# Post-norm decoder stack: normalisations moved from VectorE to GpSimd, masked scores in two buffers

**Trace summary.** How to read it: one execution, slowest core, us unless ns; L and a number is a source line. 1 busy time by engine, 2 the same in 40 slices (tenths; PEclk the granted TensorE clock), 3 DMA queues, 4 the chain that set the end, 5 groups by cost and what they waited for, 6 DMA issues and landing times.

```text
span 1653.9 us, 35568 instructions
## 1 busy us (share of the span) xinstructions
PE 1333.9 (81%) x13578; PEld 911.4 (55%) x13578; DVE 1050.6 (64%) x2600; ACT 779.4 (47%) x1431; POOL 671.7 (41%) x1211
## 2 busy tenths in 40 slices
PE   3775778888898888978898888988898988988464
PEld 1453446555665565645565565655665566656342
DVE  3453557466667667676776677776776686666453
ACT  2332445554465444644556445644556446535131
POOL 3423333245434543455333544355244453353531
PEclk9655789999999899998999799989999799999565
DMA  5000000100000000100000000100000000001000
GB/s 134 2 28 22 7 2 14 31 1 2 14 13 20 1 15 8 31 1 2 14 20 19 2 14 13 26 2 1 21 20 12 2 1 12 22 7 25 0 8 7
DMA packets 43289, 24.63 MB, mean 15 GB/s; under 512 B 23408, under 2 KB 42992, under 8 KB 43120
## 3 DMA queue, kind: packets, MB, share of 16 engines
q1 hardware_dynamic: 40704, 21.43, 4.9%
q10 hardware_dynamic: 2416, 0.91, 0.2%
HBM read 20.24 MB, written 2.10 MB: 14 GB/s over the span
## 4 chain that ended last, share of the span: by engine, by line
PE 29%; issue 16%; DVE 14%; POOL 10%; ACT 5%; DVEq 0%; POOLq 0%; ACTq 0%
DVE sc L1192 4%; PE pY L635 4%; PE pR L532 3%; PE pR L486 2%; POOL Pq L1002 2%; ACT P L835 2%; PE pO L545 1%; DVE smax L1202 1%; PE pR L673 1%; PE pA L661 1%; PE pO L554 1%; PE pB L661 1%; POOL split L964 1%; PE pA L662 1%; PE pA L663 1%
## 5 line engine op out<-in xcount | busy, mean ns | idle before, releaser
L835 ACT ACTIVATE P<-pR 120x512 f32<-120x512 f32 (+1 forms) x384 | 208.4, 595 | 270.9 <-PE pR L532 269.7
L1025 POOL TENSOR_TENSOR rstd<-ve,half 128x1 f32<-128x1 f32 x96 | 54.6, 568 | 537.9 <-DVE ve L1279 537.9
L1202 DVE TENSOR_REDUCE smax<-sc 128x8 f32<-128x960 f32 (+1 forms) x192 | 225.0, 1172 | 3.2 <-issue 0.3
L635 PE MATMUL pY<-w,ffn_buf 128*128 128x128 f32 (+1 forms) x1536 | 217.4, 286 | 8.5 <-DVE ffn_buf L1355 6.4
L1192 DVE TENSOR_TENSOR sc<-pR,mask 128x480 f32<-128x480 f32 x256 | 155.6, 649 | 92.6 <-issue 36.3
L635 PEld LDWEIGHTS pY<-w,ffn_buf 128*128 128x128 f32 (+1 forms) x1536 | 191.1, 195 | 18.2 <-issue 9.3
L964 POOL TENSOR_SCALAR split<-qk 128x128 f16<-128x128 f32 (+1 forms) x288 | 89.2, 334 | 221.6 <-ACT vaug L810 141.2
L820 ACT ACTIVATE splitT<-pM 128x1024 f16<-128x1024 f16 x96 | 98.5, 1026 | 79.4 <-PE pM L472 79.2
L1192 DVE TENSOR_TENSOR sc<-pR,causal 128x512 f32<-128x512 f32 x128 | 82.2, 683 | 81.9 <-POOL Pq L1002 45.6
L545 PE MATMUL pO<-P,vaug 120*32 120x128 f32 (+1 forms) x3072 | 118.3, 301 | 9.9 <-ACT P L835 8.6
L545 PEld LDWEIGHTS pO<-P,vaug 120*32 120x32 f32 (+1 forms) x3072 | 88.0, 120 | 52.2 <-issue 34.7
(11 more groups left out here) (260 smaller groups left out, 2982.4 us busy)
## 6 DMA issues: line engine op xcount, KB each, us to landing
mask_twice<-in_mask SPq DMA_DIRECT2D x32, 120.0 KB, 3.0
x0T<-in_xT SPq DMA_DIRECT2D x8, 256.0 KB, 2.9
x<-in_x SPq DMA_DIRECT2D x8, 256.0 KB, 3.3
out<-yout SPq DMA_DIRECT2D x8, 256.0 KB, 2.3
ctxBT<-in_ctxT SPq DMA_DIRECT2D x8, 240.0 KB, 2.8
ctxET<-in_ctxT SPq DMA_DIRECT2D x8, 240.0 KB, 2.7
mask<-in_mask SPq DMA_DIRECT2D x8, 240.0 KB, 3.0
ffn_buf<-in_w SPq DMA_DIRECT2D x1, 1408.0 KB, 7.9
```

The lines of the kernel that those rows point to most:

```text
L635: last = pe.matmul(pY[:, 128 * b:128 * b + 128], Hh[0:m, c % 4, 128 * b:128 * b + 128], w2[0:m, e, q, :], start=(q == 0 and b == 0), stop= ...
L835: act.activation(P[0:mw(st), j, :, :], bank_of("T", k, j)[0:mw(st), :].rearrange("p (g c) -> p g c", g=NQ), ACT.Exp).then_inc(s_exp, 1)
L1202: dve.tensor_reduce(smax[:, u % 2, js, :], sc[:, js, :, 0:mw(st)], AX.X, ALU.max).then_inc(s_max, 1)
```

**Timings so far.**

| what | value |
|---|---|
| time, median of three | 1652.83 us |
| profiled execution: time / span | 1655.71 us / 1653.9 us |
| busy PE / DVE / ACT / POOL | 81% / 64% / 47% / 41% |
| chain that ended last, by engine | PE 29%, issue 16%, DVE 14%, POOL 10%, ACT 5% |
| of it: `sc` L1192 / `Pq` L1002 / `smax` L1202 | 4% / 2% / 1% |
| DVE slot normalisations, L1291, 96 of them | 15.8 + 11.8 + 11.0 = 38.6 us busy |
| DVE group normalisations, L1307, 96 of them | 13.5 + 9.6 + 8.9 = 32.0 us busy |
| mean granted TensorE clock | 0.888 |

**Computes.**

```python
x = _layernorm(x + _L0_attn_ref(x, ...))             # A: 16 heads of 8, causal, plus a linear-attention part
x = _layernorm(x + _L0_xattn_ref(x, ctx_1024, ...))  # B: cross attention, 120 keys
x = _layernorm(x + _L0_ffn_ref(x, ...))              # C: 8 experts of width 352, the top 2 of them used
x = _layernorm(x + _L1_attn_ref(x, ...))             # D: agent attention
x = _layernorm(x + _L1_xattn_ref(x, ctx_1024, ...))  # E: cross attention, 120 keys
x = _layernorm(x + _L1_ffn_ref(x, ...))              # F: float8 product

def _layernorm(x, axis=-1, eps=1e-05):
    m = jnp.mean(x, axis=axis, keepdims=True)
    v = jnp.var(x, axis=axis, keepdims=True)
    return (x - m) / jnp.sqrt(v + eps)
```

```python
att = jax.nn.softmax(scores, axis=-1)
awc = att.reshape(b, H, r, seg, L) * jnp.exp(index_decays)[None, :, None, :, None]
pcs = awc.sum(axis=-2)
```

**Change tried.** The normalisations of all six sublayers move from DVE to POOL, where each follows its reciprocal root directly: `back_norm` takes the place of `back_rstd` and `last_norm`, and POOL's `group_norm` that of `group_rstd` and DVE's `group_norm`. `sc` gets a second buffer, chosen by the parity of the slot, and DVE's waits before it writes `sc` are loosened by one slot. `back_res` now waits for the normalisation of two slots before, which reads the same half of `res`.

```diff
-        sc = sb("sc", [128, NJ, NQ, 128])
+        sc = sb("sc", [128, 2, NJ, NQ, 128])
...
-                pool.tensor_tensor(Pq[0:SEG, b % 2], sc[0:SEG, :, :, 0:SEG],
+                pool.tensor_tensor(Pq[0:SEG, b % 2], sc[0:SEG, u % 2, :, :, 0:SEG],
...
-            def back_rstd(slot):
+            def back_norm(slot):
                 st, b, n, k, u = slot
                 pool.wait_ge(s_ve, k + 1)
                 pool.tensor_tensor(rstd[:, u % 2:u % 2 + 1], ve[:, u % 2:u % 2 + 1], half[:, 0:1], ALU.pow)\
                     .then_inc(s_rstd, 1)
-
-            def group_rstd(s, n):
+                pool.wait_ge(s_rstd, k + 1)
+                if st == "E":
+                    reach(pool, s_fcopy, n)
+                if st == "B":
+
+                    reach(pool, s_acc, (NE + 1) * (n - 1) + 1)
+                    reach(pool, s_gT, n)
+                pool.tensor_scalar(dst_of[st][:, b, :], res[:, u % 2, :], mv[:, u % 2, 0:1], rstd[:, u % 2:u % 2 + 1],
+                                   ALU.subtract, ALU.mult).then_inc(s_ln[st], 1)
+
+            def group_norm(s, n, src, dst):
                 pool.wait_ge(s_gve[s], n + 1)
                 pool.tensor_tensor(grs[s][:], gve[s][:], half[:], ALU.pow).then_inc(s_grs[s], 1)
+                pool.wait_ge(s_grs[s], n + 1)
+                if s == "F":
+                    pool.wait_ge(s_yout_free, 16 * (n + 1))
+                for b in range(NB):
+                    pool.tensor_scalar(dst[:, b, :], src[:, b, :], gmv[s][:, b, 0:1], grs[s][:, b:b + 1],
+                                       ALU.subtract, ALU.mult).then_inc(s_gln[s], 1)
...
-                    if p == 2: group_rstd("C", group_at(i, 2))
-                    if p == 7: group_rstd("D", group_at(i, 2))
+                    if p == 2: group_norm("C", group_at(i, 2), acc, xc)
+                    if p == 7: group_norm("D", group_at(i, 2), dacc, xd)
...
-                    if p == 8: group_rstd("F", group_at(i, 3))
+                    if p == 8: group_norm("F", group_at(i, 3), facc, yout)
...
-                if early: back_rstd(v)
+                if early: back_norm(v)
                 if f: front_split(f)
...
-                if v and not early: back_rstd(v)
+                if v and not early: back_norm(v)
...
-                    reach(dve, s_max, 2 * k - 1 + half)
-                    reach(dve, s_first, a_slots(k))
-                    dve.tensor_tensor(sc[:, j, :, 0:m], bank_of("S", k, j)[:, 0:NQ * m].rearrange("p (g c) -> p g c", g=NQ),
+                    reach(dve, s_max, 2 * k - 3 + half)
+                    reach(dve, s_first, a_slots(k - 1))
+                    dve.tensor_tensor(sc[:, u % 2, j, :, 0:m], bank_of("S", k, j)[:, 0:NQ * m].rearrange("p (g c) -> p g c", g=NQ),
...
             def back_res(slot):
                 st, b, n, k, u = slot
                 i = u % 2
                 dve.wait_ge(s_proj_out, k + 1)
+                reach(dve, s_ln_of(k - 2), ln_count(k - 2))
                 dve.tensor_tensor(res[:, i, :], pO[:, 0:128], x_of[st][:, b, :], ALU.add).then_inc(s_res, 1)
...
-            def last_norm(slot):
...
-            def group_norm(s, n, src, dst, tiles=range(NB)):
-                dve.wait_ge(s_grs[s], n + 1)
-                for b in tiles:
-                    dve.tensor_scalar(dst[:, b, :], src[:, b, :], gmv[s][:, b, 0:1], grs[s][:, b:b + 1],
-                                      ALU.subtract, ALU.mult).then_inc(s_gln[s], 1)
...
                 expert_hidden(i, p, 0)
-                if c: last_norm(c)
                 expert_hidden(i, p, 1)
```

More of the change, by code:

```diff
@@ L1201, in maxima @@
                 reach(dve, s_first, a_slots(k - 1))
-                dve.tensor_reduce(smax[:, u % 2, js, :], sc[:, js, :, 0:mw(st)], AX.X, ALU.max).then_inc(s_max, 1)
+                dve.tensor_reduce(smax[:, u % 2, js, :], sc[:, u % 2, js, :, 0:mw(st)], AX.X, ALU.max).then_inc(s_max, 1)
             def oview():
@@ L1264, in back_ylin, with s_ln_of, ln_count @@
                     .then_inc(s_y, 1)
+            def s_ln_of(k):
+                return s_ln[SLOTS[k][0]] if k >= 0 else None
+            def ln_count(k):
+                return sum(slot[0] == SLOTS[k][0] for slot in SLOTS[:k + 1]) if k >= 0 else 0
             def back_res(slot):
@@ L1465, in misc @@
                         group_stats("C", nD, acc)
-                    if at == (3, 0): group_norm("C", nD, acc, xc)
                     if at == (4, 2): agent(nD, "softmax c")
@@ L1471, in misc @@
                         group_stats("D", nD, dacc)
-                    if at == (8, 0): group_norm("D", nD, dacc, xd, (0, 1))
-                    if at == (9, 0): group_norm("D", nD, dacc, xd, (2, 3))
                 if nF is not None:
@@ L1477, in misc @@
                     if at == (8, 0): group_stats("F", nF, facc)
-                    if at == (9, 0):
-                        dve.wait_ge(s_yout_free, 16 * (nF + 1))
-                        group_norm("F", nF, facc, yout)
             def step(i, p):
-                f, g, v, c = (slot_at(i, p - lag) for lag in (0, 1, 3, 4))
+                f, g, v = (slot_at(i, p - lag) for lag in (0, 1, 3))
                 early = v and v[0] != "A"
```

**Effect.** Run time went up by 3.9%.

The changed kernel took 1715.63 us (median of four, 1714.14 to 1720.13) against 1653.0 us for the kernel before beside it: 1.0387 times the time, 95% interval 1.0365 to 1.041. It is 63 us slower, where 32 us faster was forecast. Its profiled execution has a span of 1718.3 us.

What follows compares the result with a forecast made beforehand. No engine was full; a loop of short hand-overs, tied in A steps by one score buffer, was the bound. 45 + 15 - 20 - 8 = 32 us off 1652.8 gave 1621 us, range 1585 to 1660 (8 chances in 10).

Steps and rivals of the forecast that it cites:

- The second buffer: In A steps it removes DVE's wait for POOL's subtraction before writing masked scores; 33 to 70 us counted, 45 taken.
- Relief of DVE: Taking 70.6 us of normalising off DVE helps only where DVE is on the chain (14%); 15 us gain.
- The price on POOL: POOL's 192 added 128x128 instructions at 0.3 to 0.5 us each; 60 to 95 us more busy time, mostly in idle time.
- The share of it that shows: Before splits in B and E steps 20 us back; before the shift, a fifth of group normalisations' 40 us, 8 us.
- The other side: POOL's instruction nearer 0.9 us, delaying 64 early splits and groups' shifts; 64 + 60 us at worst, near 1680; slower 0.17.

**Why the prediction was wrong.**

**The main cause.** POOL's list is strictly in order, and two short items of it feed PE: the split, which makes the next slot's scores possible, and the shift, which makes the transposed scores possible. The change put the normalisations in front of these two, at 0.80 us each on POOL instead of 0.34 to 0.49 us on DVE. With the second buffer alone the kernel took 1610.2 us; with the slot normalisations on POOL as well 1667.4 us (57 us more); with the group normalisations instead 1652.0 us (42 us more); with both, the change, 1715.6 us. PE's weight loads waited 52.0 us for the split with the buffer alone and 88.9 us in the changed kernel, and for the shift 31.6 and 66.5 us. It is length and place together. The same number of instructions in the same places, made 0.30 us long by multiplying twice by 1.0, took 0.9843 times the time of the kernel before, against 0.9747 with the buffer alone: only 16 us more. And the group normalisations at their full length, put behind the shift, cost nothing (0.9699). That the normalised tiles themselves reached their readers late isn't the cause: PE waited for them 13.8 us before and 18.2 us after.

**The second buffer: right.** 45 us were forecast and 43.5 us measured. The wait of DVE for POOL's subtraction (70.0 us before) went away completely, and its wait for PE's scores grew (68.2 to 96.7 us with the buffer alone), as had been allowed for.

**Relief of DVE: 15 us forecast, not settled.** The forecast leant on DVE's 14% of the chain, which was followed over only 74% of the span. The costs of 57 and 42 us above are already net of what DVE won by losing the work. The cleanest look is the kernel with the group normalisations on POOL but behind the shift. It frees DVE of 32 us of work and took 0.9699 times the time of before, against 0.9747 for the buffer alone; the intervals (0.9649 to 0.9749 and 0.9715 to 0.978) overlap. That is 8 us give or take 10, which fits nothing as well as half of the 15. What the slot normalisations' 38.6 us on DVE are worth was not measured by itself. Besides, DVE's busy time fell by 42 us only, where 70.6 us of work had left it: small instructions of it became longer (last section).

**The price on POOL: the first step that failed, by a factor of two.** It was taken in proportion from a 128x480 instruction of POOL with one operation, 1.49 us, as 0.3 to 0.5 us for 128x128. Measured: 0.80 us. The busy time added was 148 us, against 60 to 95 forecast. The proportion left out two things that POOL's rows of the kernel before show. A tile of 128x16 already takes 0.27 to 0.33 us, so a part of the time doesn't shrink with the tile; and a normalisation has two operations, for which the nearer row was 128x480 with a multiplication and a maximum, 1.91 us. A straight line between these gives an estimate of 0.7 us. The Trainium skill, GPSIMD Engine Reference, section 4.1 Engine selection, has GpSimd about twice slower than VectorE for operations of two inputs and roughly at line rate for those of one. By this trace the one-input normalisation with two columns is 1.6 to 2.3 times slower on POOL (0.80 against 0.34 to 0.49 us), so it behaves like the page's first case; here the measurement decides. How much hung on the price is shown by the kernel with instructions of 0.30 us, the lower end of the assumed price, in all the places of the change: its 0.9843 of the 1652.8 us is 1627 us, beside the 1621 forecast.

**The share of it that shows: the second step that failed.** For the slot normalisations 20 us were counted, 0.5 us for each of the 44 splits that PE had waited for, and it was 57 us. For the group normalisations a fifth of their length was counted, 8 us of 40, and it was 42 us of 75. The share was taken as fixed, but it grows with the length. Before, POOL reached the shift early and waited for DVE's maxima 57 times, 45.5 us in total, 0.8 us each; a slot normalisation delays by 0.91 us (0.80 and 0.11 us until it starts behind the root), and after the change POOL waited there only 20 times, 14.4 us. Of these 0.91 us, 0.60 showed on average over the 96 slots. The 32 of them that belong to A stand at the end of their step, in front of the next shift, and had no term in the sum; what these cost alone wasn't measured. Likewise the 3.1 us of a group normalisation were set against POOL's idle time, but most of that lies elsewhere in the step: of 982 us before, 537.9 us in front of the reciprocal root and 221.6 us in front of the split. It could not take in work that the list puts before the shift.

**The other side was named, with too small a time.** The strongest way to a slower kernel was given as a price near 0.9 us, for which no row was named, with 64 + 60 us back and 1680 us as the end. The mechanism is the one that happened. With the gains that the same text counted, 45 and 15 us, its own numbers give 1652.8 - 60 + 124 = 1717 us; the end was put too low by an addition that wasn't made, and that may have held down the chance of slower, 0.17. That 1717 is so near to the measured 1715.6 is in part luck: gains and costs were both counted too high (99 us and some 6 that the parts leave over, instead of 124), and 24 groups at the stated 3.6 us would be 86 us, not 60.

**What adds to it.** The parts add up to 1709 us and the change took 1716. The granted clock was 0.869 in the changed kernel's profile, 0.888 before and 0.896 with the buffer alone; PE's busy time for the same 13578 matmuls was 1363.5, 1333.9 and 1315.4 us. PE makes up 34% of the changed kernel's chain, so if these 48 us between the last two show in that proportion, some 16 of the 105 us are the clock's; this is an estimate. Whether the clock fell because PE stood idle more often, and how much of the time it makes by itself, wasn't separated.

**What to carry to other kernels.**

Before moving work to an engine that is half idle, look where in its list the idle time lies and what stands behind the new work: here 24 sets of 3.1 us in front of the item that PE waits for cost 42 us, and behind that item nothing. Count as free only the slack right in front of the critical item (how long this engine waits there for others), not the engine's idle share, and expect most of what goes beyond it to show. Price a move by a row with the same engine, shape and operations; where none has the shape, don't scale by elements alone. When a change has two parts, time each alone: here one was worth 43 us and was hidden by the other.

**What the runs showed of the hardware.**

A POOL tensor_scalar on a 128x128 float32 tile took 0.80 us when it subtracted one per-partition column and multiplied by another, and 0.30 us when it multiplied twice by 1.0. Whether the operations or the columns make the difference wasn't tested, since the edit changed both. Other rows point to the operations: on 128x480, multiplication and maximum took 1.82 us with two constants and 1.91 us with one column, while the form that multiplies twice by 1.0 took only 0.62 us on 128x512. The number of elements alone is a poor guide: 128x16 took 0.27 to 0.33 us.

Small DVE instructions took longer beside POOL's. In the changed kernel the 64x16 multiplication into `carry_w`, whose two inputs both lie in SBUF, took 0.18 us at best, 0.33 us in the median and 0.55 us in the mean (0.20 us in the mean before). Nine times, after the setup, it took over 1 us, each time beside POOL's 1.90 us subtraction, and it ended with it. One case of the kernel after (start us, us):

```profile
1157.44 1.90 POOL L1002 TENSOR_TENSOR Pq<-sc,smax 64x1024 f32<-64x1024 f32 x1
...
1158.13 1.25 DVE L1230 TENSOR_TENSOR carry_w<-rz,decay 64x16 f32<-64x16 f32 x1
...
1159.30 1.25 POOL L1074 TENSOR_TENSOR acc<-acc,ffn_buf 128x512 f32<-128x512 f32 x1
...
1159.41 1.18 DVE L1234 TENSOR_SCALAR rz<-rz,mix 128x16 f32<-128x16 f32 x1
```

POOL's subtraction ends at 1159.34 and DVE's multiplication at 1159.38; the next DVE instruction, 128x16 and 0.24 us when undisturbed, takes 1.18 us beside POOL's next one. The Trainium skill, SBUF — State Buffer, section Who interferes with whom, says that a DVE instruction with two SBUF inputs contends with a GpSimd instruction that reads SBUF, that such contention is an exclusive lock, and that issue order decides who blocks. The trace agrees for `carry_w`: it started later than POOL's instruction and ended with it. All lengthening together is some 28 us of DVE's busy time (70.6 us moved off, 42 us less busy). About half of it comes with the second buffer and not with the move: with the buffer alone DVE did the same work as before in 1065.6 us instead of 1050.6, and `carry_w` took 0.44 us in the mean, for DVE then no longer waits while POOL subtracts. That kernel was 43.5 us faster all the same. How much of the run time the lengthening makes wasn't tested; as the loss came back in kernels where POOL did the same work in another place (DVE busy 1011.3 us with the slot normalisations behind the split, 1008.7 in the change), it is not the main cause.
